# Adding the two halves of rotary embedding on GpSimd instead of in TensorE's accumulator

## The chip, the cores and the metric

One core of a Trainium2 chip runs the program once. The metric is device time in microseconds, from start to end of the execution. The engines named below are TensorE (PE, with its weight loads as PEld), VectorE (DVE), ScalarE (ACT), GpSimd (POOL) and SyncE (SP); each works through its own queue in order, and they wait for each other on semaphores.

## The reference

Sixteen sequences of 256 tokens with 128 features pass through two residual blocks. The first is a small two-layer network whose weights take one gradient step per sequence (a scan over the 16 sequences). The second is a transformer layer: attention with 16 query heads, 4 key/value heads of 64, a window of 128 tokens, a sink per head and rotary position embedding, followed by a mixture of 32 experts of which each token takes 4.

```python
def _apply_rope(x, sin, cos):
    x1, x2 = (x[..., ::2], x[..., 1::2])
    out = jnp.stack([x1 * cos - x2 * sin, x1 * sin + x2 * cos], axis=-1)
    return out.reshape(x.shape)
...
qkv = h @ qkv_w + qkv_b
q = _apply_rope(q, sin, cos)
k = _apply_rope(k, sin, cos)
logits = jnp.einsum('bhqd,bhkd->bhqk', q, k) / math.sqrt(DH)
...
x = x + _L0_attn_ref(_layernorm(x), ...)   # scan of 16 steps
x = x + _L0_ffn_ref(_layernorm(x), ...)    # attention, then experts
```

Everything is float32.

## The kernel before

The program has three blocks: a short preparation, the layers, and the experts. Tokens lie on the 128 partitions, two tiles (TPS = 2) per sequence.

The layer block is software-pipelined by hand. Each engine runs `iteration(n)` for n = 0 to 19, and an iteration works on up to five sequences at different stages: the fast-weight network of sequence n, its output and the norms of n-1 (called O), the query/key/value projections with rope of n-2 (N), attention of n-3 (A), and the output projection, gate and routing of n-4 (B). `live` says whether a stage has a sequence. All stages are live for n = 4 to 15. GpSimd scatters rows of sequence n-5 to DRAM by indirect DMA (`send`, two per unit in units 0 to 3).

An iteration has 12 units, `u` = 0 to 11. In each, attention handles one unit of 512 score columns: TensorE makes scores two units ahead (`scores`, L372 and L377), VectorE takes maxima (`maxima`, L695, then `nm`, L702, and `es`, L705), ScalarE exponentiates (`exps`, L1007, L1010), VectorE divides by the sum (`quotients`, L678, L680, L684), TensorE transposes the probabilities (`turn_probs`, L388), ScalarE copies them out (`take_probs`, L1018), and TensorE multiplies by the values (`values`, L404). The dictionary `side` of each engine hangs the other stages on certain units. The order of instructions on each engine is what the Python loops write down; nothing is reordered.

Rope is done in six chunks per sequence, c = 0 to 5, one every second unit. Chunks 0 and 1 hold 4 key heads (256 columns) and the values, chunks 2 to 5 hold 8 query heads (512 columns). At even u TensorE projects chunk u/2 into the PSUM bank `side_q` (`qkv`, L551). VectorE, between `maxima`'s first and second instruction, multiplies it into two SBUF tiles (`rope`): `t_cos` (L831) and `t_sin` (L833, L835), both double-buffered by c % 2. At odd u TensorE transposes both tiles with the identity, 128 columns at a time, and adds them in PSUM (`qk_turn`, L564 for the cosine half, L566 for the sine half). ScalarE copies the result out (`qk_out`, L1093 for keys, L1097 for queries), which frees the bank for the next chunk's projection. GpSimd's other work in an iteration is `rms2` at unit 4 (L1164 to L1169), `norms` at unit 9 (L1142 to L1156, on which VectorE's `normed_rows`, L800, waits) and `spread` at unit 10 (L1177, L1181).

The expert block gathers rows by expert, runs 40 groups of four tiles through up and down projections, scatters results (L1326), and sums them.

Of the kernel before, what the change touches and what calls it, by code (L numbers as in the profile page):

```python
# [20 lines left out]
ALU = mybir.AluOpType  # L21
# [3 lines left out]
P = 128  # L25
# [6 lines left out]
HEADS, KV, DH = 16, 4, 64  # L32
# [4 lines left out]
CHUNKS = 3 * TPS  # L37
# [192 lines left out]
def layers(m):  # L230
# [10 lines left out]
    nc, x, ident = m["nc"], m["x"], m["ident"]  # L241
    fast, fast2, b1 = m["fast"], m["fast2"], m["b1"]
    with ExitStack() as ctx:
        def sb(name, shape, dt=F32):
            return ctx.enter_context(nc.sbuf_tensor("l_" + name, shape, dt))

        def ps(name):
# [19 lines left out]
        hn, hT = sb("hn", [P, TPS, D]), sb("hT", [P, TOK])  # L267
        t_cos, t_sin = sb("t_cos", [P, 2, 512]), sb("t_sin", [P, 2, 512])
# [21 lines left out]
            "filled cleared part constants bias_in ready stat0 rs0 xn xT_ps xT z_ps zT a_ps aT az_ps a_tok z expo gelu tanh slope apdf sloped "  # L290
            "rT_ps rT hr_ps h r dh_ps da g_ps w out_ps x1 "

            "stat small norms hn hn_ps hT qkv_ps cos sin qk_ps qk_out v_out "

            "s_ps mx nm es_in exped den rec normed t_ps probT y_ps yT "

# [2 lines left out]
        s = {n: ctx.enter_context(nc.semaphore("l_" + n)) for n in names}  # L299
        block = ctx.enter_context(nc.Block())  # L300

        def live(k):
            return 0 <= k < SEQS
# [6 lines left out]
        def chunk_bank(n, c):  # L310


            return score[2] if n == 2 and c % 2 == 1 else side_q
# [14 lines left out]
        @block.sync  # L328
        def _(sp):
            start_loads(m, sp, ["small_loaded", "x_loaded", "attn_loaded"])  # L330

            sp.wait_ge(s["part"], 5)
            for k in range(3):
                sp.dma_start(m["bias3"][k:k + 1, :], part[:, k, :]) \
                    .then_inc(s["bias_in"], 16)
            start_loads(m, sp, ["moe_loaded"])

            for j in range(TAIL):
                row = EXPERTS * REGION + j * P
                sp.dma_start(m["xs"][row:row + P, :], m["zeros"][:, 0, :]).then_inc(m["tail_zeroed"], 16)  # L340
            sp.wait_ge(s["bias_in"], 3 * 16)

            sp.wait_ge(s["counted"], 1)
            for e0 in range(0, EXPERTS, 8):
                rows = nc.values_load_multi_w_load_instructions(
                    m["pad_i"][0:1, e0:e0 + 8], engines=[sp.engine], min_val=0, max_val=ROWS - PAD_ROWS)[1]
                for r in rows:
                    sp.dma_start(m["xs"][bass.ds(r, PAD_ROWS), :].rearrange("(p k) d -> p k d", p=P),
                                 m["zeros"][:]).then_inc(m["padded"], 16)

        @block.tensor
        def _(pe):
            mm, tr = nc.tensor.matmul, nc.tensor.transpose
# [200 lines left out]
            def qk_turn(n, par, c):  # L554
                N = n - 2
                if not live(N):
                    return
                if c < 2:
                    pe.wait_ge(s["v_out"], N * TPS + c + 1)
                pe.wait_ge(s["cos"], N * CHUNKS + c + 1)  # L560
                pe.wait_ge(s["sin"], 2 * (N * CHUNKS + c) + 2)
                for k in range(2 if c < 2 else 4):
                    cols = slice(k * P, (k + 1) * P)
                    mm(chunk_bank(n, c)[:, cols], t_cos[:, c % 2, cols], ident[:],  # L564
                       is_transpose=True, start=True, stop=False)
                    ins = mm(chunk_bank(n, c)[:, cols], t_sin[:, c % 2, cols], ident[:],  # L566
                             is_transpose=True, start=False, stop=True)
                ins.then_inc(s["qk_ps"], 1)


# [561 lines left out]
        @block.gpsimd  # L1132
        def _(pool):
            g = nc.gpsimd

            def norms(n, par):
                O = n - 1
                if not live(O):
                    return

                pool.wait_ge(s["stat"], 4 * O + 4)
                g.tensor_scalar(rs[:], mv[:, :, 1], EPS, None, ALU.add).then_inc(s["small"], 1)  # L1142
                g.tensor_copy(mean_all[:, bass.ds(O * TPS, TPS)], mv[:, :, 0])
                pool.wait_ge(s["small"], O * 6 + 1)
                g.tensor_tensor(rs[:], rs[:], m["neghalf"][:, 0:TPS], ALU.pow).then_inc(s["small"], 1)
                pool.wait_ge(s["small"], O * 6 + 2)
                g.tensor_tensor(sq[:], rs[:], rs[:], ALU.mult).then_inc(s["small"], 1)
                g.tensor_copy(rs_all[:, bass.ds(O * TPS, TPS)], rs[:])
                pool.wait_ge(s["small"], O * 6 + 3)
                g.tensor_tensor(sq[:], sq[:], mv[:, :, 1], ALU.mult).then_inc(s["small"], 1)  # L1150
                pool.wait_ge(s["small"], O * 6 + 4)
                g.tensor_scalar(sq[:], sq[:], EPS, None, ALU.add).then_inc(s["small"], 1)
                pool.wait_ge(s["small"], O * 6 + 5)
                g.tensor_tensor(sq[:], sq[:], m["neghalf"][:, 0:TPS], ALU.pow).then_inc(s["small"], 1)
                pool.wait_ge(s["small"], O * 6 + 6)
                g.tensor_tensor(rms[:], sq[:], rs[:], ALU.mult).then_inc(s["norms"], 1)  # L1156

            def rms2(n, par):
                B = n - 4
                if not live(B):  # L1160
                    return

                pool.wait_ge(s["ss"], B * 2 + 2)
                g.tensor_scalar(ss[:], ss[:], 1.0 / D, EPS, ALU.mult, ALU.add).then_inc(s["rms2"], 1)  # L1164
                pool.wait_ge(s["rms2"], 2 * B + 1)
                g.tensor_tensor(ss[:], ss[:], m["neghalf"][:, 0:TPS], ALU.pow).then_inc(s["rms2"], 1)

                xt = x[:, bass.ds(B * TPS, TPS), :]
                g.tensor_tensor(xt, xt, x2[:], ALU.add).then_inc(s["x_sum"], 1)  # L1169

            def spread(n, par):
                B = n - 4
                if not live(B):
                    return

                pool.wait_ge(s["place"], B + 1)
                g.tensor_tensor(prod[:], hot[:], place[:, :, None, :].broadcast_to([P, TPS, TOPK, EXPERTS]),  # L1177
                                ALU.mult).then_inc(s["prod"], 1)
                for t in range(TPS):
                    after(pool, s["masksum"], TPS * B + t)  # L1180
                    g.tensor_tensor(m["masksum"][:], m["masksum"][:], picked[:, t, :], ALU.add) \  # L1181
                        .then_inc(s["masksum"], 1)

            def send(n, par, i):

                B = n - 5
                if not live(B):
                    return
                if i == 0 and B == PAD_SEQ + 1:
                    pool.wait_ge(m["padded"], EXPERTS * 16)  # L1190
                if i == 0:
                    pool.wait_ge(s["h2"], TPS * B + TPS)
                    pool.wait_ge(s["slot"], B + 1)
                for c in range(2 * i, 2 * i + 2):
                    send_pick(m, 1 - par, c)

            side = {4: [rms2], 9: [norms], 10: [spread]}

            def iteration(n, par):
                for u in range(UNITS):  # L1200
                    if u < (TPS * TOPK // 2 if n < SEQS + 3 else 2):
                        send(n, par, u)
                    for stage in side.get(u, []):
                        stage(n, par)
                    if n == SEQS + 3 and u == 4:
                        send(n, par, 2)
                        send(n, par, 3)

            g.memset(filler[:], 0.0).then_inc(s["filled"], 1)
            g.memset(kpad[:], 0.0).then_inc(s["ready"], 1)  # L1210
            def input_scales(k, first, last):

                cols = slice(first, last)
                pool.wait_ge(s["stat0"], 2 * last)
                g.tensor_scalar(rstd0[:, cols], mv0[:, cols, 1], EPS, None, ALU.add).then_inc(s["rs0"], 1)
                pool.wait_ge(s["rs0"], 2 * k + 1)
                g.tensor_tensor(rstd0[:, cols], rstd0[:, cols], m["neghalf"][:, cols], ALU.pow).then_inc(s["rs0"], 1)

            input_scales(0, 0, TPS)
            g.memset(rs[:], 0.0).then_inc(s["ready"], 1)  # L1220
            g.affine_select(out=m["upto"][:], in_=m["upto"][:], compare_op=ALU.is_ge, fill=0.0, base=0,
                            pattern=[[1, EXPERTS], [-1, EXPERTS]], channel_multiplier=0)
            input_scales(1, TPS, 6)
            input_scales(2, 6, TILES)
            run(iteration)


# [380 lines left out]
```

## Time and profile before

| | |
|---|---|
| Median of 3 runs | 1156.49 us (1155.74 to 1157.39) |
| Profiled execution | 1155.74 us, of which the profile's span is 1153.7 us |
| TensorE busy | 87% of the span, 6676 matmuls |
| VectorE busy | 67% |
| ScalarE busy | 54% |
| GpSimd busy | 33%, 548 instructions |
| Transposes of `t_cos` and `t_sin` | 310 and 310 recorded, 76.4 and 72.7 us busy |
| `rope`'s cosine product, L831 | 93 recorded, mean 600 ns, idle before 26.6 us |
| Layer block | ends near 886 us; the expert block takes the rest |

Busy time is the time in which an engine has at least one instruction in progress. Matmuls overlap, so that 310 matmuls of 273 ns are 72.7 us busy. "Idle before" is the time the engine stood still ahead of a group, with the instruction that ended it.

### The profile page before, as it was taken

To read this page: it belongs to the slowest core of one execution; us is meant where nothing else is said; L and a number is where in the kernel's file an instruction comes from. 1 tells how busy PE (TensorE), PEld (TensorE's weight loads), DVE (VectorE), ACT (ScalarE), POOL (GpSimd) and SP (SyncE) were. 2 spreads that over 40 slices of the span, in tenths; PEclk is the share of its full clock that TensorE was granted. 3 is DMA by queue.
4 is the path that set the end of the run, shared out by engine and by line. 5 is a ranking of instruction groups with operands and counts; after the bars stand their busy time and mean duration, and the time that the engine had idled before them with its cause. 6 is when DMAs were issued, how large, how long until landed. Compare 5 with 4: busy or idle time off the path is not lost. (4 is left out here: it accounts for less than half of the span.)

```text
span 1153.7 us, 22183 instructions
## 1 busy us (share of the span) xinstructions
PE 1000.7 (87%) x6676; PEld 743.2 (64%) x6676; DVE 771.6 (67%) x3032; ACT 626.4 (54%) x2211; POOL 381.3 (33%) x548
## 2 busy tenths in 40 slices
PE   5789999999999999999999999999983598877600
PEld 2456777777777777777777777766662487766500
DVE  4547777879787787978778797887873244333308
ACT  1027575766657576666757666676661264444300
POOL 2200004132331413233141323314225277777760
PEclk8799999999999999999999999999996799999955
DMA  5910000000000000000000000000172344443129
GB/s 146 266 33 1 2 1 21 2 21 2 22 13 9 22 1 22 2 21 14 9 20 2 21 1 22 16 6 22 70 295 86 80 131 134 133 115 90 53 70 340
DMA packets 65543, 67.33 MB, mean 58 GB/s; under 512 B 14961, under 2 KB 50706, under 8 KB 65426
## 3 DMA queue, kind: packets, MB, share of 16 engines
q1 hardware_dynamic: 51858, 44.13, 12.7%
q0 software_dynamic: 9216, 19.68, 5.0%
q10 hardware_dynamic: 4352, 2.10, 0.6%
q8 instruction: 56, 0.92, 0.3%
q14 instruction: 61, 0.50, 0.1%
HBM read 30.34 MB, written 35.52 MB: 57 GB/s over the span
## 5 line engine op out<-in xcount | busy, mean ns | idle before, releaser
L1007 ACT ACTIVATE l_prob<-l_score,l_nm 128x256 f32<-128x256 f32 (+1 forms) x512 | 213.9, 442 | 1.6 <-DVE l_nm L702 1.5
L695 DVE TENSOR_REDUCE l_mx<-l_score 128x2 f32<-128x512 f32 (+1 forms) x192 | 131.8, 686 | 84.4 <-PE l_score L372 67.3
L1326 POOL DMA_INDIRECT expert_out<-e_yo,e_dest x160 | 153.7, 961 | 68.2 <-issue 36.5
L1018 ACT COPY l_probT<-l_turned 128x512 f32<-128x512 f32 x192 | 113.0, 589 | 111.1 <-PE l_turned L388 110.3
L96 POOL DMA_INDIRECT expert_rows<-h,slot x128 | 125.8, 983 | 93.5 <-DVE slot L929 46.5
L684 DVE TENSOR_SCALAR l_prob<-l_prob,l_rec 128x256 f32<-128x256 f32 (+1 forms) x512 | 136.8, 319 | 6.8
L372 PE MATMUL l_score<-l_kpad,l_qT 128*128 128x512 f32 x256 | 130.7, 592 | 0.0
L404 PE MATMUL l_turned<-l_probT,l_vv 128*64 128x128 f32 x1536 | 126.5, 285 | 2.3 <-ACT l_probT L1018 2.3
L388 PE MATMUL l_turned<-ident_sb,l_prob 128*128 128x128 f32 x768 | 121.2, 280 | 1.8 <-DVE l_prob L684 1.6
L404 PEld LDWEIGHTS l_turned<-l_probT,l_vv 128*64 128x64 f32 x1536 | 79.9, 136 | 66.2 <-ACT l_probT L1018 39.7
L1007 ACT ACTIVATION_READ_ACCUMULATOR l_prob<-l_score,l_nm 128x1 f32 x512 | 115.4, 225 | 0.0
L1142 POOL TENSOR_SCALAR l_rs<-l_mv 128x2 f32<-128x2 f32 x16 | 3.6, 226 | 311.2 <-DVE l_mv L792 311.2
L388 PEld LDWEIGHTS l_turned<-ident_sb,l_prob 128*128 128x128 f32 x768 | 85.2, 141 | 19.6 <-issue 19.6
L551 PE MATMUL l_side_q<-wqkv_sb,l_hT 128*128 128x512 f32 x186 | 95.9, 597 | 0.0
L1467 ACT ACTIVATE e_yo<-e_p_y,e_mine 128x128 f32<-128x128 f32 x160 | 45.7, 369 | 86.0 <-DMA expert_out<-e_yo,e_dest 76.0
L1408 DVE COPY e_hidT<-e_p_h 128x512 f32<-128x512 f32 x40 | 27.7, 692 | 83.4 <-PE e_p_h L1534 83.4
L1524 PE MATMUL e_p_up<-wup_sb,e_xT 128*128 x320 | 78.5, 390 | 0.0
L564 PE MATMUL l_side_q<-ident_sb,l_t_cos 128*128 128x128 f32 x310 | 76.4, 284 | 0.0
L831 DVE TENSOR_TENSOR l_t_cos<-l_side_q,rope_sb 128x512 f32<-128x512 f32 (+1 forms) x93 | 55.8, 600 | 26.6 <-PE l_side_q L551 26.6
L1543 PE MATMUL e_p_y<-wdown_sb,e_hidT 128*128 x320 | 46.2, 290 | 30.6 <-ACT e_yo L1467 29.7
L566 PE MATMUL l_side_q<-ident_sb,l_t_sin 128*128 128x128 f32 x310 | 72.7, 273 | 0.0
L585 PE MATMUL l_side_g<-wproj_sb,l_yT 128*128 128x128 f32 x512 | 70.1, 281 | 0.0
(246 smaller groups left out, 2108.9 us busy)
## 6 DMA issues: line engine op xcount, KB each, us to landing
expert_rows<-zeros SPq DMA_DIRECT2D x32, 350.0 KB
e_xt<-expert_rows SPq DMA_DIRECT2D x160, 70.0 KB
e_rows<-expert_out SPq DMA_DIRECT2D x16, 512.0 KB, 5.9
wup_sb<-in_wup SPq DMA_DIRECT2D x1, 4096.0 KB, 14.5
expert_out<-e_yo,e_dest POOLq DMA_INDIRECT x160
expert_rows<-zeros SPq DMA_DIRECT2D x32, 70.0 KB, 2.1
expert_rows<-h,slot POOLq DMA_INDIRECT x128, 2.3
out_x<-e_res ACTq DMA_DIRECT2D x16, 128.0 KB, 5.7
```

The lines of the kernel that those rows point to most:

```text
L96: m["nc"].gpsimd.indirect_dma_start(m["xs"], bass.IndirectOffsetOnAxis(ap=m["slot"][:, par, c:c + 1], axis=0), m["h2"][:, par, c // TOPK, ...
L372: mm(dst[:], qT[:, ap, pairs[0], P:TOK], kpad[:, ap, g2, :, :], start=False, stop=True) \
L388: ins = tr(turned[u % 2][:, k * P:(k + 1) * P], prob[:, u % 2, k * P:(k + 1) * P], ident[:])
L404: ins = mm(dst, vv[:, ap, k if second else 0, g * DH:(g + 1) * DH], probT[:, u % 2, blk * P:(blk + 1) * P], start=(k == 0 or not second), ...
L551: mm(dst[:], hT[:, t * P:(t + 1) * P], m["wqkv"][:, part * 512:(part + 1) * 512], start=False, stop=True).then_inc(s["qkv_ps"], 1)
L564: mm(chunk_bank(n, c)[:, cols], t_cos[:, c % 2, cols], ident[:], is_transpose=True, start=True, stop=False)
L684: ins = V.tensor_scalar(prob[:, b, j * k:(j + 1) * k], prob[:, b, j * k:(j + 1) * k], rec[:, b, j:j + 1], None, ALU.mult)
L695: V.tensor_reduce(mx[:, b, 0:w], score[u % 3][:].rearrange("p (h k) -> p h k", h=w), AX.X, ALU.max).then_inc(s["mx"], 1)
L1007: ins = A_.activation(prob[:, b, cols], score[u % 3][:, cols], ACT.Exp, bias=nm[:, b, j:j + 1], scale=0.125, accum_out=sums[:, b, j:j + 1])
L1018: A_.copy(probT[:, u % 2, :], turned[u % 2][:]).then_inc(s["probT"], 1)
L1326: g_.indirect_dma_start(m["ys"], bass.IndirectOffsetOnAxis(ap=dest[:, g % FOUND, j:j + 1], axis=0), yo[:, g % YO, j, :], None).then_inc(se ...
L1524: ins = mm(p_up[g % 2][:, j, :], xT[:, g % 2, j, :], m["wup"][:, bass.ds(expert(g, j) * (2 * DFF), 2 * DFF)], start=True, stop=True)
```

## The change

In `qk_turn`, TensorE no longer transposes both tiles into one accumulator: it transposes `t_cos` alone, once for each 128 columns. A new GpSimd stage, `rope_add`, adds `t_sin` into `t_cos` in SBUF ahead of that, over 256 columns in chunks 0 and 1 and 512 in the others. It waits for VectorE's last rope product (`sin`) and signals `added`, a new semaphore, on which TensorE waits in place of `cos` and `sin`. `rope_add` stands at the start of every even unit in GpSimd's queue, ahead of that unit's sends and side stages. VectorE's and ScalarE's code is unchanged.

```diff
-                pe.wait_ge(s["cos"], N * CHUNKS + c + 1)
-                pe.wait_ge(s["sin"], 2 * (N * CHUNKS + c) + 2)
+                pe.wait_ge(s["added"], N * CHUNKS + c + 1)
                 for k in range(2 if c < 2 else 4):
-                    cols = slice(k * P, (k + 1) * P)
-                    mm(chunk_bank(n, c)[:, cols], t_cos[:, c % 2, cols], ident[:],
-                       is_transpose=True, start=True, stop=False)
-                    ins = mm(chunk_bank(n, c)[:, cols], t_sin[:, c % 2, cols], ident[:],
-                             is_transpose=True, start=False, stop=True)
+                    ins = tr(chunk_bank(n, c)[:, k * P:(k + 1) * P], t_cos[:, c % 2, k * P:(k + 1) * P], ident[:])
                 ins.then_inc(s["qk_ps"], 1)
...
+            def rope_add(n, par, c):
+                N = n - 2
+                if not live(N):
+                    return
+                w = (4 if c < 2 else 8) * DH
+                pool.wait_ge(s["sin"], 2 * (N * CHUNKS + c) + 2)
+                g.tensor_tensor(t_cos[:, c % 2, 0:w], t_cos[:, c % 2, 0:w], t_sin[:, c % 2, 0:w], ALU.add).then_inc(s["added"], 1)
...
             def iteration(n, par):
                 for u in range(UNITS):
+                    if u % 2 == 0:
+                        rope_add(n, par, u // 2)
                     if u < (TPS * TOPK // 2 if n < SEQS + 3 else 2):
                         send(n, par, u)
                     for stage in side.get(u, []):
```

## Rows read from the trace of the kernel before

**Rows 1.** The page, busy time and share of the span of each engine.

```profile
PE 1000.7 (87%) x6676; PEld 743.2 (64%) x6676; DVE 771.6 (67%) x3032; ACT 626.4 (54%) x2211; POOL 381.3 (33%) x548
```

**Rows 2.** Busy time by stretch: from:to, length, then each engine, clock, DMA.

```profile
480.00:520.00 40.00, 40.00 (x271) 29.11 (x269) 31.70 (x128) 27.01 (x95) 13.41 (x23) 1.00 0.05 16
```

**Rows 3.** Timeline of GpSimd, the norms of iterations 4 and 15: start, duration.

```profile
178.47 0.22 POOL L1142 TENSOR_SCALAR l_rs<-l_mv 128x2 f32<-128x2 f32 x1 [17.97 <-DVE l_mv L792]
...
733.36 0.22 POOL L1142 TENSOR_SCALAR l_rs<-l_mv 128x2 f32<-128x2 f32 x1 [17.94 <-DVE l_mv L792]
```

**Rows 4.** Timeline of TensorE and its weight loads around the turn of chunk 2.

```profile
513.05 0.33 PE L564 MATMUL l_side_q<-ident_sb,l_t_cos 128*128 128x128 f32 x1
...
513.98 0.60 PE L388 MATMUL l_turned<-ident_sb,l_prob 128*128 128x128 f32 x4
...
515.51 0.10 PEld L356 LDWEIGHTS l_side_q<-bias_bf,ones_bf 128*128 128x128 bf16 x1 [0.25 <-ACT l_qT L1097]
```

**Rows 5.** GpSimd by line: count, busy us, mean ns, idle before.

```profile
L1169 POOL TENSOR_TENSOR x_all<-x_all,l_x 128x256 f32<-128x256 f32 x16 | 11.8, 739 | 0.0
...
L1147 POOL TENSOR_TENSOR l_sq<-l_rs 128x2 f32<-128x2 f32 x16 | 3.1, 195 | 1.3
```

**Rows 6.** VectorE beside GpSimd: timeline rows, and L678's durations (min/median/max).

```profile
535.21 0.22 DVE L912 TENSOR_TENSOR l_place<-l_side_g,base_e 128x64 f32<-128x64 f32 x1
...
535.50 0.73 POOL L1177 TENSOR_TENSOR l_prod<-l_hot,l_place 128x256 f32<-128x256 f32 x1 [0.85 <-DVE l_place L912]
535.53 0.28 DVE L811 SCALAR_TENSOR_TENSOR fast<-l_side_f,fast 128x128 f32<-128x128 f32 x1
...
535.79 0.45 DVE L678 TENSOR_TENSOR l_sums<-l_sums,l_es 128x4 f32<-128x4 f32 x1
...
L678 DVE TENSOR_TENSOR l_sums<-l_sums,l_es x192: 94/152/454, 89.6 to 860.6; 128x2 f32<-128x2 f32 x128, 128x4 f32<-128x4 f32 x64
...
878.08 0.71 POOL L1169 TENSOR_TENSOR x_all<-x_all,l_x 128x256 f32<-128x256 f32 x1
878.20 0.88 DVE L869 TENSOR_SCALAR h<-l_x,l_ss 128x128 f32<-128x128 f32 x2 [7.92 <-POOL l_ss L1166]
...
515.00 0.47 DVE L869 TENSOR_SCALAR h<-l_x,l_ss 128x128 f32<-128x128 f32 x2
```

**Rows 7.** Timeline of units 4 to 11 of iteration 11, rows of three engines.

```profile
510.24 0.41 DVE L835 TENSOR_TENSOR l_t_sin<-l_side_q,rope_sb 128x256 f32<-128x256 f32 x1
...
510.75 0.16 DVE L705 TENSOR_TENSOR l_es<-l_nm,negsink 128x2 f32<-128x2 f32 x1
...
522.03 0.23 DVE L877 COPY l_glog<-l_side_g 128x64 f32<-128x64 f32 x1 [0.57 <-PE l_side_g L607]
...
525.52 0.69 DVE L831 TENSOR_TENSOR l_t_cos<-l_side_q,rope_sb 128x512 f32<-128x512 f32 x1 [0.38 <-PE l_side_q L551]
...
534.45 0.21 POOL L1156 TENSOR_TENSOR l_rms<-l_sq,l_rs 128x2 f32<-128x2 f32 x1
...
534.69 0.60 DVE L800 TENSOR_SCALAR l_hn<-x_all,l_mv,l_rms 128x128 f32<-128x128 f32 x2
...
536.50 0.93 DVE L684 TENSOR_SCALAR l_prob<-l_prob,l_rec 128x128 f32<-128x128 f32 x4
...
538.53 0.60 PE L388 MATMUL l_turned<-ident_sb,l_prob 128*128 128x128 f32 x4
```

**Rows 8.** Timeline of VectorE and GpSimd, units 0 to 2 of the next iteration.

```profile
541.32 0.42 DVE L831 TENSOR_TENSOR l_t_cos<-l_side_q,rope_sb 128x256 f32<-128x256 f32 x1 [0.35 <-PE l_side_q L551]
541.68 0.96 POOL L96 DMA_INDIRECT expert_rows<-h,slot  x1 [0.30 <-issue]
...
544.79 0.69 DVE L695 TENSOR_REDUCE l_mx<-l_score 128x2 f32<-128x512 f32 x1 [1.46 <-PE l_score L372]
...
550.30 0.42 DVE L831 TENSOR_TENSOR l_t_cos<-l_side_q,rope_sb 128x256 f32<-128x256 f32 x1 [0.38 <-PE l_side_q L551]
```

More of the change, by code:

```diff
@@ L291, in layers @@
             "rT_ps rT hr_ps h r dh_ps da g_ps w out_ps x1 "
-            "stat small norms hn hn_ps hT qkv_ps cos sin qk_ps qk_out v_out "
+            "stat small norms hn hn_ps hT qkv_ps cos sin added qk_ps qk_out v_out "
             "s_ps mx nm es_in exped den rec normed t_ps probT y_ps yT "
```

## The prediction, made before the changed kernel was run

> **What bounds the kernel now.** I read the page's busy line first: over the whole run TensorE is busy 87% of the span and VectorE 67% [rows 1]. That average mixes two stages, so I then took one stretch in the middle of the layer stage, and there TensorE is busy for all of 40 us, VectorE for 31.7, ScalarE for 27.0, GpSimd for 13.4 [rows 2]. A loop iteration takes (733.36 - 178.47) / 11 = 50.45 us [rows 3]. Twelve iterations (n = 4 to 15) run all parts; rope runs in sixteen (n = 2 to 17), four of them lighter. After the layers comes the expert stage, which the diff leaves alone. So the question is what one iteration gains or loses.
>
> A mean busy share hides the order of the work. VectorE's 31.7 of 40 us is not spread evenly. The timeline shows it idle 0.57 us before L877, then 0.38 before the rope of chunk 4, 0.35 before chunk 0's rope, and then nearly only around units 0 to 4 (1.46 before L695 is one of those) [rows 7, 8]. From chunk 2's rope at unit 4 to unit 11 it has almost no idle time, with TensorE waiting for its output at every unit.
>
> **What is removed.** Twenty transposing matmuls an iteration (two in each of chunks 0 and 1, four in each of 2 to 5). The eight of chunk 2 occupy TensorE from 513.05 to 513.98, where the next group starts: 0.93 us, so halving saves 0.465 us in a 512-column chunk and 0.23 in a small one [rows 4]. Sum: 4 x 0.465 + 2 x 0.23 = 2.32 us an iteration. Not all of it is kept: chunk 3's projection (weight load at 515.51) waited 0.25 us for ScalarE's copy of chunk 2's queries, which stands behind exponentials [rows 4]. I take chunk 2's 0.465 as lost there, which leaves 1.86. TensorE's separate wait for "cos" goes too; I cost that at nothing, as "sin" follows it on the same engine.
>
> **What is added.** Six adds on GpSimd, all from SBUF. There is no such add of 512 elements before; a tensor_tensor of 256 elements takes 0.739 us and one of 2 takes 0.195 [rows 5], so the slope is 0.544 / 254 = 2.14 ns an element and 512 elements are estimated at 1.29 us. Bounds: 0.74 from below, twice 0.739 = 1.48 from above. A small chunk's add (256 elements) is 0.74.
>
> Is an add late for TensorE? Chunk 2's sine half ends at 510.65, a GpSimd instruction starts 0.07 us behind its releaser (L912 ends at 535.43, L1177 starts at 535.50), so the add ends at 512.01, and TensorE asks at 513.05 [rows 4, 6, 7]. It is covered with 1.0 us to spare; the other chunks have a similar or longer run of TensorE work between projection and turn.
>
> What is queued behind it on GpSimd: the scattered sends of units 0 to 3, two a unit, each 0.96 + 0.30 us [rows 8]. Chunk 0's add stands ahead of the first, chunk 1's behind four of them, 5.0 us in a gap of 9 us between the two ropes (541.32, 550.30) [rows 8]. The sends then end a few us later and nobody waits for them in the iteration. Chunk 5's add comes behind the norms chain, which ends at 534.45 + 0.21 = 534.66, and ahead of L1177, which moves by about half a microsecond [rows 7]. All that is hidden.
>
> **The cost is on VectorE.** [Rows 6] hold it. While GpSimd runs L1177 (SBUF + SBUF, 535.50 to 536.23), VectorE's L678, which also reads two SBUF tiles, takes 0.45 us, ends at 536.24 with it, and over all 192 has a median of 152 ns. L811, in the same stretch, with one input in PSUM, takes 0.28. While GpSimd runs L1169 (878.08 to 878.79), L869, an SBUF to SBUF tensor_scalar, takes 0.88 us a pair; undisturbed it takes 0.47. So a VectorE instruction of these kinds stands still until GpSimd's instruction ends, and everything behind it in VectorE's queue stands too.
>
> The Trainium skill, page "SBUF — State Buffer", section "Who interferes with whom", says the same: a DVE instruction with two SBUF inputs and a GpSimd one that reads SBUF exclude each other for the whole instruction, the first to start holds the port. By that rule the trace agrees (0.45 against 0.15 us), and it speaks against this change: with it the sum is the one below, without it the first rival's.
>
> Each add is released by rope's last instruction, and right behind that VectorE goes on with nm (L702) and es (L705), SBUF + SBUF. L705 starts 0.10 us after L835's end (510.75 against 510.65) and GpSimd would start at 0.07 [rows 6, 7]. GpSimd is first by 0.03 us. L705 would end at the add's end, 0.07 + 1.29 = 1.36 us behind L835, instead of 0.26: VectorE is late by 1.10 us for a chunk of 512 elements, and by 0.55 for one of 256. For chunk 5 the add starts at 534.66 behind the norms and holds hn (L800, SBUF to SBUF, 534.69) until 535.95: 1.26 us [rows 7].
>
> Sum over units 4 to 11: 3 x 1.10 + 1.26 = 4.56 us. VectorE's idle time on the way absorbs 0.57 + 0.38 = 0.95, so at unit 11 it is 3.61 us late. There TensorE turns the probabilities at 538.53, and VectorE had them scaled at 536.50 + 0.93 = 537.43 [rows 7]: 1.10 us of slack. TensorE is therefore held to 3.61 - 1.10 = 2.51 us later than now, and what it saved in chunks 3 to 5 is used up in waiting. Earlier units would show parts of the same delay (unit 5's turn, the ranks of unit 9), which are inside this sum, not beside it. In units 0 to 4 VectorE is 1.10 us later than TensorE plus 0.55 for chunk 0's add, and its idle 0.35 + 1.46 = 1.81 us takes this up [rows 8], so there TensorE runs at its own pace and the two small chunks give back 2 x 0.23. Period: 50.45 + 2.51 - 0.46 = 52.5, +2.05 us.
>
> **Total.** Twelve iterations: 12 x 2.05 = 24.6 us. The 0.03 us race is thin: if L705 slips in first, the hold falls on a later instruction of that kind and is shorter by some 0.2 us (an estimate: L705 done and one PSUM instruction more) in each of chunks 2 to 4. I take off 3 us for that over the run. The four lighter iterations have room on VectorE and less to lose: I put them at 0 (between -1.9 and +2 each, both kept for the range). 24.6 - 3 = 21.6. The profiled execution took 1155.74 us (span 1153.7 and 2.0 around it), which is 0.75 below the median 1156.49. 1155.74 + 21.6 = 1177.3, and 0.75 more against the median: 1178.1.
>
> **Rivals.**
> - *TensorE-bound all through, no hold that matters.* For it: TensorE busy 40.00 of 40 us [rows 2]. Against: [rows 6]. It gives 16 x 1.86 = 30 us less, 1126.7 (1119 if chunk 2's saving is kept). A partial form, in which L705 and its like mostly start ahead of the add and GpSimd waits instead, decides at a hold of (0.95 + 1.10) / 4 = 0.51 us a chunk: below it nothing reaches TensorE. Between the two lie 1127 to 1150.
> - *Hold and saving cancel.* Needs a hold of 0.63 us a chunk: 4 x 0.63 - 0.95 - 1.10 = 0.47, less the 0.46 of the small chunks. Nothing in the rows gives 0.63 for 512 elements; within 2.3 us of before, 1156.5.
> - *The add is late for TensorE itself.* Needs an add of over 2.3 us; [rows 5] bound it by 1.48. For 0.5 us late in each of 64 large chunks, 32 us more: 1188 without the port's hold.
> - *The transposes cost no less.* Plain transposes of the same tile run at the pace of L388, four in 0.60 with overlap [rows 4]; no reason for another.
>
> **How the numbers follow.** Hold on VectorE decides: 0.80 (its own range 1165 to 1192: 1.4 to 2.8 us an iteration with the lighter ones at either end). TensorE-bound, full or partial: 0.13. Cancelled: 0.04. Add late: 0.03. A measurement of this kernel can tell about 0.2% (2.3 us) from no change. Slower: 0.80 + 0.03 = 0.83; same 0.04; faster 0.13. The 8-in-10 range takes the likeliest case with a little of the partial form below it: 1160 to 1193.
>
> **What would show it.** Right: L705 of VectorE at up to 1.3 us where it took 0.16, ending with the GpSimd add; L800 held likewise; TensorE idle with VectorE's L684 or L901 as releaser; a period near 52.5 us; adds of about 1.29 and 0.74 us; fewer transposes and a chunk-2 turn of 0.47 us. Wrong: L705 unchanged and the add begun later or stretched (it yielded), TensorE still at 40 of 40, a period near 48.6. The forecast would also fail if VectorE's late output were taken up by slack that I did not see at units 5 to 11.

## The result, and the profile after

The changed kernel takes 1178.43 us in the median of four runs (1175.15 to 1180.01) against 1156.34 before: a ratio of 1.0187, 95% interval 1.0172 to 1.0203. It is 22.1 us slower. The forecast was 1178.1; the sum behind it, as the section on the prediction shows, had several terms off that nearly cancel.

The page's busy line of the changed kernel answers to [rows 1], and the stretch below it to [rows 2] (from:to, length, then each engine, clock, DMA).

```profile
PE 981.5 (83%) x6262; PEld 716.8 (61%) x6356; DVE 844.2 (72%) x3032; ACT 629.5 (53%) x2211; POOL 484.6 (41%) x644
```

```profile
480.00:520.00 40.00, 37.50 (x254) 27.30 (x258) 34.09 (x125) 23.91 (x92) 15.75 (x24) 1.00 0.05 16
```

TensorE has fewer matmuls (6356 weight loads against 6676: 320 fewer, which is 20 in each of 16 iterations) and is busy for 37.5 instead of 40 of 40 us, at a granted clock of 1.00 in both. The work saved is less than 2 us an iteration, and an engine that sets the pace would stay busy with what is left: it now waits. VectorE executes the same 3032 instructions and is busy 844.2 - 771.6 = 72.6 us longer. A change that leaves an engine's code alone and lengthens its busy time suggests instructions that stand still while they count as busy.

The timeline of GpSimd gives the period, as in [rows 3]: the norms of iterations 4 and 15.

```profile
179.31 0.22 POOL L1145 TENSOR_SCALAR l_rs<-l_mv 128x2 f32<-128x2 f32 x1 [4.45 <-DVE l_mv L787]
...
750.71 0.22 POOL L1145 TENSOR_SCALAR l_rs<-l_mv 128x2 f32<-128x2 f32 x1 [4.44 <-DVE l_mv L787]
```

(750.71 - 179.31) / 11 = 51.95 us, against 50.45: 1.50 us more in each full iteration.

By shape, the adds on GpSimd (count, busy us, mean ns, idle before), and then by line the two VectorE instructions they hold, es (L705 before) and hn (L800 before):

```profile
L1137 POOL TENSOR_TENSOR l_t_cos<-l_t_cos,l_t_sin 128x512 f32<-128x512 f32 x64 | 81.0, 1266 | 262.1 <-DVE l_t_sin L830 262.1
L1137 POOL TENSOR_TENSOR l_t_cos<-l_t_cos,l_t_sin 128x256 f32<-128x256 f32 x32 | 23.1, 723 | 128.6 <-DVE l_t_sin L830 128.6
```

```profile
L700 DVE TENSOR_TENSOR l_es<-l_nm,negsink 128x2 f32<-128x2 f32 (+1 forms) x192 | 98.5, 513 | 6.6
...
L795 DVE TENSOR_SCALAR l_hn<-x_all,l_mv,l_rms 128x128 f32<-128x128 f32 x32 | 23.5, 773 | 5.5 <-POOL l_rms L1159 5.4
```

The adds take 1.27 and 0.72 us. es has a mean of 513 ns; the kernel without adds (below) has 161 for the same 192 instructions. One such pair, and then the stretch from unit 7 to unit 0, in the timeline of iteration 12; these rows answer to [rows 7] and the first of [rows 8].

```profile
571.53 0.41 DVE L830 TENSOR_TENSOR l_t_sin<-l_side_q,rope_sb 128x256 f32<-128x256 f32 x1
...
572.03 1.26 POOL L1137 TENSOR_TENSOR l_t_cos<-l_t_cos,l_t_sin 128x512 f32<-128x512 f32 x1 [4.02 <-DVE l_t_sin L830]
...
572.04 1.26 DVE L700 TENSOR_TENSOR l_es<-l_nm,negsink 128x2 f32<-128x2 f32 x1
...
574.51 0.90 DVE L679 TENSOR_SCALAR l_prob<-l_prob,l_rec 128x128 f32<-128x128 f32 x4
...
584.79 0.22 DVE L872 COPY l_glog<-l_side_g 128x64 f32<-128x64 f32 x1
...
587.69 0.68 DVE L826 TENSOR_TENSOR l_t_cos<-l_side_q,rope_sb 128x512 f32<-128x512 f32 x1
...
597.84 1.27 POOL L1137 TENSOR_TENSOR l_t_cos<-l_t_cos,l_t_sin 128x512 f32<-128x512 f32 x1
...
597.92 1.53 DVE L795 TENSOR_SCALAR l_hn<-x_all,l_mv,l_rms 128x128 f32<-128x128 f32 x2 [0.16 <-POOL l_rms L1159]
...
600.65 0.93 DVE L679 TENSOR_SCALAR l_prob<-l_prob,l_rec 128x128 f32<-128x128 f32 x4
...
605.05 0.42 DVE L826 TENSOR_TENSOR l_t_cos<-l_side_q,rope_sb 128x256 f32<-128x256 f32 x1
```

es, two elements wide, starts 0.01 us behind the add's start and ends 0.01 behind its end. L872, L826 at 587.69 and L826 at 605.05 have lost the idle time in brackets that their counterparts had before (0.57, 0.38, 0.35): VectorE no longer stops there. TensorE, which had no such waits, now has these (the same timeline):

```profile
575.56 0.63 PE L388 MATMUL l_turned<-ident_sb,l_prob 128*128 128x128 f32 x4 [0.56 <-DVE l_prob L679]
...
591.74 0.19 PE L613 MATMUL l_side_g<-masksum,ones_bf 128*128 128x32 bf16 x1 [1.20 <-DVE l_picked L896]
...
592.75 0.63 PE L388 MATMUL l_turned<-ident_sb,l_prob 128*128 128x128 f32 x4 [0.24 <-DVE l_prob L679]
...
601.73 0.63 PE L388 MATMUL l_turned<-ident_sb,l_prob 128*128 128x128 f32 x4 [0.76 <-DVE l_prob L679]
```

### The profile page after: what moved, and what is told of

It reads as the page before. It is cut to its first block and busy times, and to the rows that moved or that the text cites. A ratio compares the mean times of both kernels' runs of the same rounds, so it can differ in the third digit from the quotient of the medians.

```text
span 1177.7 us, 21481 instructions
## 1 busy us (share of the span) xinstructions
PE 981.5 (83%) x6262; PEld 716.8 (61%) x6356; DVE 844.2 (72%) x3032; ACT 629.5 (53%) x2211; POOL 484.6 (41%) x644
## 5 line engine op out<-in xcount | busy, mean ns | idle before, releaser
L1137 POOL TENSOR_TENSOR l_t_cos<-l_t_cos,l_t_sin 128x512 f32<-128x512 f32 (+1 forms) x96 | 104.1, 1085 | 390.7 <-DVE l_t_sin L830 390.7
L679 DVE TENSOR_SCALAR l_prob<-l_prob,l_rec 128x256 f32<-128x256 f32 (+1 forms) x512 | 136.8, 321 | 6.8
L700 DVE TENSOR_TENSOR l_es<-l_nm,negsink 128x2 f32<-128x2 f32 (+1 forms) x192 | 98.5, 513 | 6.6
L1529 PE MATMUL e_p_up<-wup_sb,e_xT 128*128 x320 | 84.5, 412 | 0.0
L1529 PEld LDWEIGHTS e_p_up<-wup_sb,e_xT 128*128 128x128 f32 x320 | 63.8, 210 | 8.2
L377 PE MATMUL l_score<-l_kpad,l_qT 128*128 128x256 f32 x256 | 66.6, 383 | 1.5
L580 PEld LDWEIGHTS l_side_g<-wproj_sb,l_yT 128*128 128x128 f32 x512 | 64.6, 194 | 5.1 <-issue 2.3
```

The lines of the kernel that those rows point to most:

```text
L580: ins = mm(side_g[:, cols], yT[:, par, p, cols], m["wproj"][:, p, :], start=False, stop=(p == PAIRS - 1))
L679: ins = V.tensor_scalar(prob[:, b, j * k:(j + 1) * k], prob[:, b, j * k:(j + 1) * k], rec[:, b, j:j + 1], None, ALU.mult)
L1137: g.tensor_tensor(t_cos[:, c % 2, 0:w], t_cos[:, c % 2, 0:w], t_sin[:, c % 2, 0:w], ALU.add).then_inc(s["added"], 1)
L1529: ins = mm(p_up[g % 2][:, j, :], xT[:, g % 2, j, :], m["wup"][:, bass.ds(expert(g, j) * (2 * DFF), 2 * DFF)], start=True, stop=True)
```

## The experiments

Each kernel was timed against the kernel before, whose median in the three sets was 1156.56, 1156.86 and 1156.88 us. The period is measured between the norms of iterations 4 and 15. Most ratios differ from 1 by less than 2%, but their intervals are clear of it; those of the add on VectorE and of chunks 0, 1 and 4 are so close to 1 that they are best read as no change.

| kernel | us | ratio (95%) | period |
|---|---|---|---|
| before | 1156.3 | | 50.45 |
| the change | 1178.4 | 1.0187 (1.0172 to 1.0203) | 51.95 |
| adds alone | 1185.4 | 1.0248 (1.0231 to 1.0265) | 52.37 |
| saving alone | 1128.3 | 0.9754 (0.9737 to 0.9770) | 48.69 |
| GpSimd writes only | 1152.5 | 0.9967 (0.9954 to 0.9979) | 50.29 |
| add on VectorE | 1154.6 | 0.9979 (0.9970 to 0.9989) | 50.43 |
| chunks 0, 1 | 1147.8 | 0.9926 (0.9910 to 0.9943) | 50.00 |
| chunks 0, 1, 3 | 1143.8 | 0.9891 (0.9874 to 0.9907) | 49.57 |
| chunks 0, 1, 4 | 1155.2 | 0.9988 (0.9979 to 0.9998) | 50.45 |
| not in the last two | 1173.4 | 1.0145 (1.0128 to 1.0162) | 51.96 |
| es first, all chunks | 1170.1 | 1.0115 (1.0098 to 1.0132) | 51.59 |
| es first, chunks 0, 1, 3 | 1142.9 | 0.9879 (0.9863 to 0.9896) | 49.58 |

**The adds alone.** From the changed kernel:

```diff
-                pe.wait_ge(s["added"], N * CHUNKS + c + 1)
+                pe.wait_ge(s["sin"], 2 * (N * CHUNKS + c) + 2)
...
-                    ins = tr(chunk_bank(n, c)[:, k * P:(k + 1) * P], t_cos[...], ident[:])
+                    # both tiles turned and summed, as before the change
...
-                g.tensor_tensor(t_cos[:, c % 2, 0:w], t_cos[:, c % 2, 0:w], t_sin[:, c % 2, 0:w], ALU.add)
+                g.tensor_tensor(spare[:, c % 2, 0:w], t_cos[:, c % 2, 0:w], t_sin[:, c % 2, 0:w], ALU.add)
```

> The six adds are done on GpSimd at the same place and from the same tiles, but into a spare tile that nobody uses; TensorE turns and sums both tiles as in the kernel before, and waits for the sine half alone. (VectorE waits for the add of two chunks ago, which is long done.) Hold theory: VectorE's es (SBUF + SBUF) stands until each add ends, nothing is saved on TensorE, so the iteration is some 1.9 to 2.5 us longer than 50.45 and the time 1182 to 1190 us. Rival (the cost of the change is TensorE waiting behind the longer way VectorE, GpSimd, TensorE): nobody waits for the adds here, so the time is that of before, 1156 us.

Measured 1185.4 us. TensorE does not wait for these adds, and the kernel is the slowest of all. The way VectorE, GpSimd, TensorE is not what costs. Its period is 1.92 us over that before, and 0.42 over the changed kernel's: about the two small chunks' saving (0.45, measured below with chunks 0 and 1). So in the changed kernel the halved turns of the four large chunks are worth next to nothing.

**The saving alone.** TensorE turns the cosine tile alone, once, and no engine adds; the sine half is missing from the result.

```diff
-                pe.wait_ge(s["added"], N * CHUNKS + c + 1)
+                pe.wait_ge(s["sin"], 2 * (N * CHUNKS + c) + 2)
...
-                    if u % 2 == 0:
-                        rope_add(n, par, u // 2)
```

> The change without its adds: TensorE turns the cosine tile alone, once, and waits for the sine half; GpSimd does nothing new. The sine half is left out of the result. Both theories: this is the saving by itself. 1.86 us an iteration if the copy of chunk 2's queries still holds chunk 3's projection, 2.3 if not: 1156.3 - 30 = 1126 us (1119 to 1130), period 48.1 to 48.6 us. If the turns cost TensorE no time: 1156.

Measured 1128.3 us, 28 less than before, and a period shorter by 1.76 us. The saving is real; the adds take away more than all of it, 50.1 us. In this kernel's trace, the weight load of chunk 3's projection:

```profile
499.47 0.10 PEld L356 LDWEIGHTS l_side_q<-bias_bf,ones_bf 128*128 128x128 bf16 x1 [0.68 <-ACT l_qT L1092]
```

It waits 0.68 us for ScalarE's copy of chunk 2's queries, where it waited 0.25 before [rows 4], and comes 2.44 us behind the start of chunk 2's turn (497.03), as before (515.51 - 513.05 = 2.46). So the shorter turn of chunk 2 gains nothing.

**GpSimd writes but does not read.** The add is replaced by a fill that lasts as long:

```diff
-                g.tensor_tensor(t_cos[:, c % 2, 0:w], t_cos[:, c % 2, 0:w], t_sin[:, c % 2, 0:w], ALU.add).then_inc(s["added"], 1)
+                g.memset(spare[:, 0:750 if c < 2 else 1390], 0.0).then_inc(s["added"], 1)
```

> As the changed kernel, but in place of each add GpSimd fills a spare tile (1390 or 750 elements a partition, meant to last as long as the adds, 1.26 and 0.72 us), behind the same wait and with the same signal to TensorE. It reads no SBUF. The sine half is left out of the result. Hold theory, in the form that the two engines share the way by which they read: no hold, VectorE's es takes 0.16 us, and the time is that of the kernel without adds, about 1127 us. If the hold comes with any GpSimd instruction, or if it is the queue and the way over GpSimd that cost: about 1178 us.

Measured 1152.5 us: neither number. The rows by line of that kernel say why. First VectorE, then GpSimd:

```profile
L701 DVE TENSOR_TENSOR l_es<-l_nm,negsink 128x2 f32<-128x2 f32 (+1 forms) x192 | 31.0, 161 | 6.6
...
L796 DVE TENSOR_SCALAR l_hn<-x_all,l_mv,l_rms 128x128 f32<-128x128 f32 x32 | 20.2, 1091 | 5.7 <-POOL l_rms L1161 5.7
...
L888 DVE CAST l_idxf<-l_idx 128x16 f32<-128x16 uint32 x16 | 16.5, 1028 | 0.0
```

```profile
L1139 POOL MEMSET l_spare<- 128x1390 f32 (+1 forms) x96 | 103.8, 1081 | 382.1 <-DVE l_t_sin L831 382.1
```

es, with its two SBUF inputs, is not held at all (161 ns, as without adds). But a cast within SBUF right behind the start of chunk 4's fill goes from 168 to 1028 ns, and hn, a tensor_scalar within SBUF, from 344 to 1091. One fill of chunk 4, and the cast beside it:

```profile
523.86 1.26 POOL L1139 MEMSET l_spare<- 128x1390 f32 x1 [6.88 <-DVE l_t_sin L831]
```

```profile
523.92 1.23 DVE L888 CAST l_idxf<-l_idx 128x16 f32<-128x16 uint32 x1
```

In these runs there are two kinds of hold: one of instructions with two SBUF inputs, seen only against a GpSimd instruction that reads; one of a cast and a tensor_scalar from SBUF to SBUF, seen against one that only writes as well. The theory in the form in which I had put it, "shared way of reading", was half of it. The Trainium skill, "SBUF — State Buffer", "Who interferes with whom", has both kinds: an instruction with two SBUF inputs contends with a GpSimd instruction that reads SBUF and not with one that only writes it, and copy, cast and tensor_scalar can enter two-port modes, which contend with GpSimd. The trace agrees (es 161 against 513 ns; cast 1028 against 168).

That these two instructions make up the 24 us by which this kernel is slower than the one without adds is read from the rows and was not tried alone. In the iteration shown the cast is 1.06 us longer and the pair of hn 0.70 (1.30 against 0.60), which is enough for it; no other group of VectorE is over 5 us longer in the whole run.

The run also rules out GpSimd's queue and the signal path as the main cost of the change: both are as in the changed kernel, which is 26 us slower.

**The add on VectorE.**

```diff
+                v.wait_ge(s["sin"], 2 * (N * CHUNKS + c) + 2)
+                w = heads * DH
+                V.tensor_tensor(t_cos[:, c % 2, 0:w], t_cos[:, c % 2, 0:w], t_sin[:, c % 2, 0:w], ALU.add).then_inc(s["added"], 1)
```

> As the changed kernel, but VectorE does the adds itself, right behind the sine half; GpSimd has none. VectorE pays some 0.6 + 0.1 us for 512 elements and 0.45 for 256. Hold theory: VectorE is late by 4 x 0.7 = 2.8 us over units 4 to 11, where its idle time took up 1.39 and its lead over TensorE 1.10, so some 0.3 us reach TensorE; it keeps about 1.5 of its 1.86 us: 1132 us (1127 to 1142), period about 49. If VectorE's length and not the hold of 1.10 us were the limit from the first microsecond on (no slack): 4 x 0.7 - 1.86 is more than nothing, 1160 or above.

```profile
L833 DVE TENSOR_TENSOR l_t_cos<-l_t_cos,l_t_sin 128x512 f32<-128x512 f32 x64 | 44.3, 692 | 2.2
```

Measured 1154.6 us, a miss: I expected 1132. The add costs what I thought (0.69 us, which overlaps its follower a little), so the price was right and the use of the slack wrong. I let VectorE's lateness use up its lead over TensorE and then let TensorE keep its saving as well. But the lead is measured against TensorE's old pace: a TensorE that is 1.3 us earlier by unit 11 has consumed it. The prediction's way of summing, with the sizes found in the changed kernel's trace (see the section on the prediction), gives it: 4 x 0.7 - 1.33 absorbed - 1.10 + 0.15 = 0.52 us later at unit 11, less 0.44 for the small chunks, +0.1; measured -0.02. It is still 24 us better than the same add on GpSimd: an instruction of 0.69 us on the busy engine cost it less than the 1.10 us for which it stood behind the other one.

**Which chunks.** In four kernels a condition decides whether a chunk takes the new way or the old one (`ADDED` is (0, 1), (0, 1, 3) or (0, 1, 4); in the fourth the condition is `N < SEQS - 2`).

```diff
+                if c in ADDED:
+                    pe.wait_ge(s["added"], N * len(ADDED) + ADDED.index(c) + 1)
+                else:
+                    pe.wait_ge(s["sin"], 2 * (N * CHUNKS + c) + 2)
...
-                if not live(N):
+                if not live(N) or not (c in ADDED):
```

> Only chunks 0 and 1 (keys, 256 columns) are added on GpSimd; chunks 2 to 5 are turned and summed on TensorE as before. Hold theory with slack: the two holds of 0.56 us fall where VectorE has idle time, so TensorE keeps 2 x 0.22 us an iteration: period 50.0, time 1156.4 - 16 x 0.44 = 1149.5 us. If every hold on VectorE costs something: the same as before or slower.

> Chunks 0, 1 and 3 are added on GpSimd, the others as before. VectorE is held 1.10 us at chunk 3, but its idle time right behind (ahead of the gate's copy and of chunk 4's rope, 1.29 us in the changed kernel) takes that up, and TensorE keeps chunk 3's 0.44 as well: period 49.6, time 1142.5 us (1140 to 1147). Rival (the number of large adds decides, not their place): the same time as with chunks 0, 1 and 4.

> Chunks 0, 1 and 4 are added on GpSimd, the others as before: as many adds and as many matmuls saved as with chunks 0, 1 and 3. Here the hold of 1.10 us comes behind VectorE's last idle time. It is 0.4 longer than its lead over TensorE for the ranks of unit 9 and is not made up by unit 11: period about 50.2, time 1153 us (1149 to 1157). Rival (number, not place): equal to the kernel with chunks 0, 1 and 3.

Measured 1147.8, 1143.8 and 1155.2 us. All three came out near what the slack theory had (1149.5, 1142.5, 1153), and the two that were given a range lie in it. The last two differ in one digit of the source: they have the same number of adds and of matmuls, and the hold lasts 1.10 us in both. Where VectorE had idle time behind it (chunk 3), TensorE keeps its saving (0.43 us a period); where it had none (chunk 4), the kernel takes 11.4 us more, and the period is that of the kernel before, 50.45, not the 50.2 that was expected. TensorE's own waits from 200 to 800 us (waiter, releaser, us in total, times, longest), first with chunk 3, then with chunk 4:

```profile
PE l_turned L406 <- ACT l_probT L1025: 0.6, 1, 0.6
PE l_turned L390 <- DVE l_prob L691: 0.3, 1, 0.3
PE l_side_f L535 <- DVE l_hn L807: 0.2, 1, 0.2
```

```profile
PE l_side_g L625 <- DVE l_picked L908: 4.6, 12, 0.4
PE l_turned L390 <- DVE l_prob L691: 3.2, 13, 0.3
PE l_turned L406 <- ACT l_probT L1025: 0.6, 1, 0.6
```

With chunk 4 TensorE waits once an iteration for the ranks' input and once for scaled probabilities, 0.4 + 0.3 us; with chunk 3 practically never. These waits make up some 0.6 of the 0.88 us by which the periods differ; the rest was not traced.

**The last iterations.**

> The changed kernel, but for the last two sequences that have rope (iterations 16 and 17, where the fast-weight network has ended) TensorE sums as before and GpSimd adds nothing. In the changed kernel's trace the start of the norms in iteration 16 is 18.8 us later than before and the end of the layers 23.4. If those last iterations cost 4 to 6 us by their own holds (the prediction had them at 0): 1173 us (1172 to 1175). If the late part comes from elsewhere (the zero rows' transfers, the expert stage): 1178.

Measured 1173.4 us, so what the change does in iterations 16 and 17 accounts for 5.1 us. The start of iteration 16's norms and the table load with which the expert stage begins, in the changed kernel and in this one:

```profile
798.90 0.23 POOL L1145 TENSOR_SCALAR l_rs<-l_mv 128x2 f32<-128x2 f32 x1 [4.45 <-DVE l_mv L787]
...
910.52 1.28 ACT L1448 ACT_TABLE_LOAD   x1 [3.87 <-PEq L243]
```

```profile
798.68 0.23 POOL L1155 TENSOR_SCALAR l_rs<-l_mv 128x2 f32<-128x2 f32 x1 [16.02 <-DVE l_mv L797]
...
905.54 1.28 ACT L1458 ACT_TABLE_LOAD   x1 [3.86 <-PEq L243]
```

111.6 against 106.9 us (before: 107.0). In the changed kernel TensorE waits there 1.56, 1.85 and 1.16 us at a time for VectorE:

```profile
830.02 0.63 PE L388 MATMUL l_turned<-ident_sb,l_prob 128*128 128x128 f32 x4 [1.56 <-DVE l_prob L679]
...
844.22 0.19 PE L613 MATMUL l_side_g<-masksum,ones_bf 128*128 128x32 bf16 x1 [1.85 <-DVE l_picked L896]
...
854.31 0.63 PE L388 MATMUL l_turned<-ident_sb,l_prob 128*128 128x128 f32 x4 [1.16 <-DVE l_prob L679]
```

There is a second loss in these iterations, in the granted clock. Two stretches of the changed kernel, and then the same two of this one (columns as in [rows 2], the clock third from the end):

```profile
804.00:810.00 6.00, 5.23 (x22) 3.73 (x21) 4.41 (x16) 2.73 (x9) 0.96 (x3) 0.72 0.00 0
844.00:850.00 6.00, 5.62 (x28) 2.68 (x30) 3.74 (x14) 2.94 (x12) 0.00 (x0) 0.72 0.00 0
```

```profile
804.00:810.00 6.00, 5.91 (x37) 4.26 (x37) 4.82 (x21) 3.84 (x13) 3.03 (x3) 1.00 0.07 24
844.00:850.00 6.00, 6.00 (x47) 4.65 (x47) 5.72 (x26) 4.03 (x15) 2.02 (x4) 1.00 0.07 23
```

In the changed kernel part of each stretch ran at the lower of TensorE's two levels (1.2 instead of 2.4 GHz; from 806 to 808 us the granted clock was 0.50), where TensorE had just stood for 1.23 and 0.77 us (until 803.67 and 805.28) and for 1.85 us (until 844.22). By an estimate from these rows that is worth up to (1 - 0.72) x 12 = 3.4 us. It can't be the whole: the kernel with the adds alone has the clock at 1.00 from 790 to 870 us, and still takes 159.6 us from the start of iteration 15's norms to the table load, against 153.8 before (159.8 in the changed kernel, 153.6 in this one). How the 5.1 us divide between waiting and clock is not shown.

**es ahead of rope.** If only the late es mattered, sending it out first would cure the change.

```diff
-                if between:
-                    between()
-                if live(A):
-
                     v.wait_ge(s["mx"], done)
...
                     V.tensor_tensor(es[:, b, 0:w], nm[:, b, 0:w], sink, ALU.subtract).then_inc(s["es_in"], 1)
+                if between:
+                    between()
```

> The changed kernel, but VectorE computes nm and es ahead of rope, so that both are out before the add starts and ScalarE never waits for a held es. If what matters is that the whole VectorE queue stands until the add ends, the hold only moves on to the next instruction that reads SBUF twice or copies within SBUF (for chunk 2 behind 0.45 us of work on PSUM, for chunk 3 behind 0.5, for chunk 4 to the cast of the indices at once): 4.0 in place of 4.25 us over units 4 to 11, period about 51.7, time 1175 us (1171 to 1179). Rival (the loss goes by es, for which ScalarE's last exponential and so the denominators wait): that wait is gone, and the time falls below 1156.

```profile
L697 DVE TENSOR_TENSOR l_es<-l_nm,negsink 128x2 f32<-128x2 f32 (+1 forms) x192 | 31.0, 161 | 6.6
...
L852 DVE CUSTOM_DVE_ANT_0 l_x2sq<-l_x 128x128 f32<-128x128 f32 x32 | 19.9, 655 | 0.5
...
L761 DVE TENSOR_TENSOR l_cdf<-l_inv,l_h 128x64 f32<-128x64 f32 x16 | 14.3, 895 | 0.0
```

Measured 1170.1 us, a little under the range I gave. es is free (161 ns), and the hold has moved to the next instructions with two SBUF inputs (L852 multiplies l_x by itself): 655 ns (the changed kernel has 291 there) and 895 (209). It is shorter, as VectorE does other work while the add runs, and that is worth 8 us, but not the 22.

> The kernel with chunks 0, 1 and 3 added on GpSimd, and nm and es ahead of rope as well. The hold at chunk 3 was already taken up by VectorE's idle time, so next to nothing changes: 1143.8 us, within 2. If a shorter hold gave TensorE more: below 1141.

Measured 1142.9 us: as expected, the hold at chunk 3 was hidden already. This and the kernel with chunks 0, 1 and 3 are 1.1 to 1.2% faster than before; their intervals overlap.

## Why the prediction was right, and where its sum was off

The lateness at unit 5, below, is measured against this row of the kernel before; the others against [rows 7].

```profile
512.15 0.90 DVE L684 TENSOR_SCALAR l_prob<-l_prob,l_rec 128x128 f32<-128x128 f32 x4
```

- **The mechanism.** The hold, not the way over GpSimd, decides. Shown by the adds alone (slower with TensorE not waiting for them) and by the write-only kernel (es free, 26 us faster than the changed kernel).
- **Size of a saving.** 1.86 us an iteration said, 1.76 measured alone. That chunk 2's part is lost behind ScalarE's copy was said from one row, and the kernel without adds bears it out (the weight load at 499.47). In the changed kernel it makes no difference, since no large chunk's saving counts there.
- **Price of an add.** 1.29 and 0.74 said, 1.27 and 0.72 measured. The race that I called thin (0.03 us) was 0.01 to 0.03, and GpSimd won it all 76 times in chunks 0 to 4. So the 3 us that I took off for lost races correspond to nothing in the run.
- **Holds.** Positions from the start of rope's last instruction of chunk 2, before (510.24, [rows 7]) and after (571.53), show VectorE's lateness grow: +1.07 at L679 (574.51), +1.47 at L872, +0.88 at chunk 4's rope, +1.94 at hn, +2.86 at unit 11's L679 (600.65). That is 1.07 + 1.10 + 1.10 + 0.92 = 4.19 of holds (said: 4.56), of which 1.33 is absorbed (said: 0.95). In chunk 5 I had charged hn the whole time to the add's end, 1.26, without taking off the 0.34 that one hn takes by itself, as I had done for es; measured 0.92. The named idle pieces, 0.57 and 0.38, are all gone, and short waits between instructions gave 0.38 more. I had read only the idle time that the rows put in brackets.
- **At TensorE.** Lead of 1.10 said; 0.95 usable, since 0.15 us remains between the end of the scaling (601.58) and the turn (601.73). TensorE is late by 1.91 (said 2.51), and 1.91 less two small savings is about the 1.50 a period that was measured (said 2.05). This is the term that was mis-sized: twelve iterations gave 18 us, not 24.6. The prediction also has TensorE "waiting for its output at every unit" before the change. It did not wait there: it was busy for 40.00 of 40 us [rows 2], and used VectorE's output 1.10 us after it was ready.
- **The lighter iterations.** Put at 0, with a bound of +2 each. The last two cost 5.1 us together, above that bound. I had taken their looseness from the absence of stages and not from rows: in the kernel before, VectorE is busy for 0.81 of the time from 780 to 840 us, as from 200 to 700. The waits there are single ones of up to 1.85 us, and beside such waits the granted clock fell twice, which the prediction did not have at all.
- So the middle was 6.6 us too high and the deduction of 3 us made up part of it; the end was 5.1 us too low. These terms add up to 18 + 5.1 = 23.1, where 22.1 was measured; the last 1 us is not accounted for. The agreement to 0.3 us is luck; the sign, the place and the mechanism are not.

## What to carry to other kernels

Before moving elementwise work from one engine to GpSimd, look at what VectorE runs at that moment: its instructions with two SBUF inputs, and its casts and tensor_scalars within SBUF, stood still here until the GpSimd instruction beside them ended, and so did the queue behind them. The size of the hold goes by GpSimd's duration (1.10 us for an add of 1.27), not VectorE's; place such work where VectorE is idle or on PSUM right behind it, and try it for each place by itself, since here chunk 3 gained and its neighbour, chunk 4, lost. And a lead between two engines can be spent once: either on the one's lateness or on the other's gain.

## What the runs showed of the hardware

- A VectorE instruction of two elements a partition (es) took 1.26 us beside a 1.26 us GpSimd add and ended with it; beside a GpSimd fill of the same length it took 0.16.
- A cast of 16 elements a partition took 1.03 us on average and hn 1.09 in the kernel with such fills, against 0.17 and 0.34 without.
- GpSimd's add, released by rope's last instruction, started 0.01 to 0.03 us ahead of es, the second instruction behind that on VectorE, and held it: 76 times of 76.
- The same adds cost VectorE less as its own instructions (0.69 us) than as GpSimd's (1.10 us of standing still).
- The granted clock was 0.72 in 6 us in which or just before which TensorE had stood for 1.23 and 0.77 us, and 0.72 again in 6 us with a wait of 1.85 us; behind a wait of 1.56 us, and in the full iterations with waits of up to 1.20 us, it stayed at 1.00.
